# Four layers in one kernel: adapter preparation spread over the tile, and x3 transposed by DMA

## The chip, the cores and the metric

The kernel runs on one core of a Trainium2 chip. The core has TensorE (matrix products, results in PSUM), VectorE, ScalarE and GpSimd for elementwise work, and SyncE, which only issues DMAs. The metric is the device time of one execution in microseconds. The kernel before took 1396.12 us (median of 3 runs, 1396.05 to 1398.66). In names of instructions PE is TensorE, DVE is VectorE, ACT is ScalarE, POOL is GpSimd and SP is SyncE.

## What is computed

Sixty-four batches of 64 x 1024 values run through four layers with a residual sum after each. Layers 0 and 2 take one of 16 weight matrices by the batch's id; layers 1 and 3 have a fixed 1024 x 1024 matrix and a low-rank addition (layer 3 gated by the two best of eight experts).

```python
def reference(x, itok_B_0_15, itok_B_0_2, itok_B_0_7, ...):
    # L0
    x = x + einsum('bct,bcd->bdt', x, W0[itok_B_0_15])
    # L1
    x = x + x @ W1.T + 0.5 * (x @ lora_A[itok_B_0_2]) @ lora_B.T
    # L2
    x = x + einsum('bsi,boi->bso', x, weight[itok_B_0_15])
    # L3
    logits = x @ Wr.T + 5.0 * one_hot(itok_B_0_7)
    gates = softmax over the two largest logits, zero elsewhere
    x = x + x @ W.T + 2.0 * sum_e gates_e * (x @ A_e.T) @ B_e.T
    return x
```

The names are shortened; the softmax is written in words.

## The kernel before

Two batches make a tile of 128 rows, so there are 32 tiles. The batches are sorted by adapter id (the W2 weight of layer 2), so that a new adapter comes only 15 times after the first one. Weights and rows are kept as pairs of f16, a high and a low part, and each product is three passes (high by high, high by low, low by high). With 8 blocks of 128 input columns and two halves of 512 output columns a full product is 48 matmuls.

TensorE runs, for tile t: layer 1 of tile t (`layer1`: the projection onto the low-rank matrices L1144, the product L1152, in it the transposes of x3 of tile t-1, L1137, and of the low-rank operand, L1173, then its matmuls L1166); layer 3 of tile t-1 (`layer3`: projection, layer 0 of tile t+1, product, gated transposes L1213); layer 2 of tile t (`layer2`, L1259, or L1265 with 64 rows when the tile has two adapters). x1, x2 and x3 are the inputs of layers 1, 2 and 3. Between layers VectorE adds the product to the row tile (add_x2 L780, add_x3 L793, make_out L799), ScalarE takes the row maximum (L481), VectorE a power of two from it, ScalarE writes the high part into `parts` (L474) and VectorE the low part (L765). x1's and x2's parts are transposed by DMA into xT (ScalarE issues it, L507); x3's by TensorE into PSUM, from where ScalarE copies them (L494, L495).

The order on each engine is the order in which the code is written; semaphores tie the engines together, and each engine waits at an instruction for the counts it needs. Whatever stands behind a waiting instruction on the same engine waits with it.

A new adapter is prepared one tile ahead. Its 4 MB come in four chunks into `raw` (SyncE, L332); ScalarE runs a bound pass over each (`bound_adapter`, L437), which gives four partial maxima; VectorE joins them (L655), GpSimd takes the maximum over partitions (L408), VectorE forms the scale (L644 to L666), ScalarE writes four high chunks (L430) and VectorE four low chunks (L692) into one of the two slots of `w2`. All this begins in `tile_end(t)`, once layer 3 of tile t-1 is done (the bound passes write their unneeded output over xT[2]), and stands on ScalarE ahead of x3's row maximum. The last low chunks are made in the next tile.

During the preamble, before tile 1, the maxima over partitions are taken on TensorE: a transpose of the maxima to a row (L1124), a reduction on VectorE (L674), and a matmul with ones that casts the result to all partitions (L1126).

## Time and profile before

| | |
|---|---|
| median of 3 runs | 1396.12 us |
| the profiled execution | 1394.41 us |
| its span, first to last instruction | 1392.6 us |
| granted TensorE clock, mean | 0.982 |
| TensorE busy | 1291.4 us |
| VectorE busy | 677.0 us |
| ScalarE busy | 599.3 us |
| GpSimd busy | 9.3 us |

Busy times overlap, and a busy TensorE says little of how fast it runs; so the time is best read from the distance between the same instruction in two tiles, and from the idle time ahead of an instruction, which the timeline shows in brackets with what ended it. An arrow points from the instruction waited for to the one that waited. "issue" is idle time for which the trace shows no wait: register loads and branches fall there.

### The profile page before, as it was taken

What the parts mean: (1) busy time and instruction counts of PE and PEld (TensorE: products, weight loads), DVE (VectorE), ACT (ScalarE), POOL (GpSimd) and SP (SyncE); (2) the same over time, 40 slices, a digit from 0 to 9 for tenths busy, and PEclk for the clock granted to TensorE, in tenths of its full rate; (3) what the DMA queues carried; (4) which work ended last, traced back from release to release, by engine and by line L of the source; (5) the groups of instructions that cost most, each with busy time, mean ns of one, the idle gap of its engine ahead of it and who ended that gap; (6) DMA issues with size and microseconds to landing.
All of it is one profiled execution on the core that took longest, in us unless ns stands there. A gap on an engine that the chain in (4) does not pass through costs nothing.

```text
span 1392.6 us, 25113 instructions
## 1 busy us (share of the span) xinstructions
PE 1291.4 (93%) x7415; PEld 674.5 (48%) x7416; DVE 677.0 (49%) x1645; ACT 599.3 (43%) x724; POOL 9.3 (1%) x36
## 2 busy tenths in 40 slices
PE   3789999999999999999998998998999998999977
PEld 2345444554554554455444554554544554544534
DVE  5864357343536434463654536334436335436352
ACT  5752465226344226534566344226244226243441
POOL 0000000000000000000000000000000000000000
PEclk9889999999999999999999999999999999999999
DMA  7505350252351153425444351152442252532501
GB/s 285 190 1 161 85 177 20 61 182 46 75 168 38 39 182 106 121 61 173 144 116 112 66 177 34 42 182 46 117 126 48 45 165 56 162 71 61 166 16 31
DMA packets 153670, 144.64 MB, mean 104 GB/s; under 512 B 135632, under 2 KB 135760, under 8 KB 144432
## 3 DMA queue, kind: packets, MB, share of 16 engines
q1 hardware_dynamic: 26768, 112.36, 24.1%
q10 hardware_dynamic: 126880, 31.99, 12.6%
q8 instruction: 13, 0.21, 0.1%
q14 instruction: 9, 0.07, 0.0%
HBM read 95.57 MB, written 16.78 MB: 81 GB/s over the span
## 4 chain that ended last, share of the span: by engine, by line
issue 90%; POOLq 5%; PE 2%; DVE 1%; DVEq 0%; ACT 0%; POOL 0%; SPq 0%; DMA 0%; ACTq 0%
PE psY L1152 1%; POOLq L262 1%; POOLq L263 1%; POOLq L261 1%; PE psZ L1259 1%; POOLq L266 1%; POOLq L55 0%; POOLq L418 0%; DVEq L710 0%; POOLq L407 0%; POOL wall L408 0%; DMA consts<-in_consts 0%; ACT w L430 0%; SPq L359 0%; PE psS L1144 0%
## 5 line engine op out<-in xcount | busy, mean ns | idle before, releaser
L1152 PE MATMUL psY<-w,x1T 128*128 128x512 f16 x1584 | 366.0, 387 | 0.0
L1152 PE MATMUL psY<-w,x3T 128*128 128x512 f16 x1488 | 331.3, 379 | 1.0 <-DVE xs L780 0.9
L1259 PE MATMUL psZ<-w,x2T 128*128 128x512 f16 x1296 | 286.7, 381 | 5.0 <-DVEq L710 5.0
L1152 PEld LDWEIGHTS psY<-w,x1T 128*128 128x128 f16 x1584 | 155.6, 100 | 174.9 <-issue 13.5
L1152 PEld LDWEIGHTS psY<-w,x3T 128*128 128x128 f16 x1488 | 145.5, 98 | 180.0 <-issue 16.5
L1259 PEld LDWEIGHTS psZ<-w,x2T 128*128 128x128 f16 x1296 | 125.0, 98 | 160.7 <-issue 15.3
L692 DVE SCALAR_TENSOR_TENSOR w<-raw,wscale,w 128x2048 f32 (+1 forms) x64 | 147.8, 2349 | 43.0 <-ACT w L430 35.6
L765 DVE SCALAR_TENSOR_TENSOR parts<-xs,scale,parts 128x1024 f16<-128x1024 f32 x96 | 123.1, 1282 | 69.3 <-ACT parts L474 69.3
L430 ACT ACTIVATE w<-raw,wscale 128x2048 f32 (+1 forms) x64 | 126.2, 1996 | 52.9 <-DVE wscale L666 52.9
L474 ACT ACTIVATE parts<-xs,scale 128x1024 f16<-128x1024 f32 x96 | 110.2, 1148 | 60.5 <-DVE scale L732 60.5
L437 ACT ACTIVATE x3T<-raw 128x2048 bf16<-128x2048 f32 x60 | 114.6, 1910 | 34.0 <-issue 32.6
L780 DVE SCALAR_TENSOR_TENSOR xs<-psY,unscale,xs 128x1024 f32<-128x1024 f32 x32 | 41.1, 1284 | 127.9 <-PE psY L1166 117.2
L516 ACT CAST hgT<-psU 128x256 fp32r<-128x256 f32 x32 | 11.9, 372 | 193.5 <-PE psU L1213 191.6
L481 ACT ACTIVATE x3T<-xs 128x1024 bf16<-128x1024 f32 x30 | 31.7, 1057 | 147.5 <-DVE xs L793 147.5
L793 DVE SCALAR_TENSOR_TENSOR xs<-psZ,unscale,xs 128x1024 f32<-128x1024 f32 x32 | 41.1, 1283 | 102.7 <-DMA out<-xs 64.5
L1137 PE MATMUL psT<-identh,parts 128*128 128x128 f16 x560 | 41.3, 233 | 43.9 <-DVE parts L765 39.2
L644 DVE TENSOR_SCALAR flip<-rowmax 128x1 int32<-128x1 int32 x96 | 14.6, 153 | 125.3 <-ACT x1T L481 124.3
L655 DVE TENSOR_REDUCE wmax<-partmax 128x1 f32<-128x4 f32 (+1 forms) x20 | 3.1, 156 | 143.1 <-ACT x3T L437 140.1
L1144 PE MATMUL psS<-a,x1T 128*128 128x160 f16 (+1 forms) x792 | 63.1, 239 | 3.0 <-ACT x1T L499 2.4
L1144 PEld LDWEIGHTS psS<-a,x1T 128*128 128x128 f16 x792 | 58.7, 101 | 11.7 <-issue 3.1
L1111 PE MATMUL psZ<-xs,w 128*128 128x512 f32 x128 | 63.6, 620 | 0.9 <-DMA w<-in_W 0.9
L1137 PEld LDWEIGHTS psT<-identh,parts 128*128 128x128 f16 x560 | 36.4, 105 | 55.5 <-issue 51.8
(159 smaller groups left out, 971.1 us busy)
## 6 DMA issues: line engine op xcount, KB each, us to landing
raw<-in_W SPq DMA_DIRECT2D x64, 1024.0 KB, 6.5
xs<-in_x SPq DMA_DIRECT2D x64, 256.0 KB, 3.4
out<-xs SPq DMA_DIRECT2D x64, 256.0 KB, 3.0
w<-in_W SPq DMA_DIRECT2D x8, 1024.0 KB, 8.0
w<-in_W SPq DMA_DIRECT2D x64, 16.0 KB, 2.0
w<-in_A SPq DMA_DIRECT2D x1, 640.0 KB, 3.5
w<-in_A SPq DMA_DIRECT2D x1, 544.0 KB, 12.0
x3T<-in_B SPq DMA_DIRECT2D x1, 512.0 KB, 10.2
```

The source lines that it names most:

```text
L430: nc.scalar.activation(dst(at, m), src[:, at:m], ACT.Copy, scale=scale_ap).then_inc(done, 1)
L437: nc.scalar.activation(over[:, 0:m - at], src[:, at:m], ACT.Abs, accum_out=partmax[:, column:column + 1]).then_inc(partmax_ready, adds)
L474: nc.scalar.activation(parts[:, HI, :], (x1, x2, x3_of(u))[n], ACT.Copy, scale=scale[:, n:n + 1]).then_inc(hi_ready[n], 1)
L692: nc.vector.scalar_tensor_tensor(out=lo(c, m), in0=src[:, c:m], scalar=scale_ap, in1=hi(c, m), op0=ALU.mult, op1=ALU.subtract).then_inc(lo ...
L765: nc.vector.scalar_tensor_tensor(out=parts[:, LO, :], in0=src, scalar=scale[:, n:n + 1], in1=parts[:, HI, :], op0=ALU.mult, op1=ALU.subtra ...
L780: nc.vector.scalar_tensor_tensor(out=x2, in0=psY[:, :], scalar=unscale[:, 0:1], in1=x1, op0=ALU.mult, op1=ALU.add).then_inc(x_ready[1], 1)
L793: nc.vector.scalar_tensor_tensor(out=x3_of(u), in0=psZ[:, :], scalar=unscale[:, 1:2], in1=x2, op0=ALU.mult, op1=ALU.add).then_inc(x_ready[ ...
L1111: last = nc.tensor.matmul(psZ[:, cols], w0[:, :], xin[:, cols], start=True, stop=True)
L1137: last = nc.tensor.transpose(psT[:, part, k, :], parts[:, part, k * P:k * P + P], identh[:, :])
L1144: last = nc.tensor.matmul(psS[:, 0:n], xt[:, xp, k, :], w[:, wp, k * n:k * n + n], start=(k == 0 and i == 0), stop=(k == K - 1 and i == 2))
L1152: nc.tensor.matmul(psY[:, n * BANK:n * BANK + BANK], xt[:, xp, k, :], w[:, wp, k * D + n * BANK:k * D + n * BANK + BANK], start=(k == 0 an ...
L1259: last = nc.tensor.matmul(psZ[:, cols], xT[1][:, xp, k, :], weights2(v, wp, k, n), start=start, stop=stop)
```

## The change

Four edits.

1. Transposes. x3 is transposed by DMA too (but for tile 0 and the last tile), and SyncE issues all DMA transposes instead of ScalarE, each after waiting for the high and the low part. The two PSUM copies on ScalarE go, and so does the small copy that stood ahead of each DMA issue there.
2. Loads. The adapter's four chunks are loaded from ScalarE, at the start of a tile, instead of from SyncE.
3. Preparation. Of the four bound passes two stand behind x2's high part, one behind x1's row maximum, and one at the start of layer 2. The maximum over partitions goes by TensorE: its row transpose stands between the two halves of layer 2 and the cast behind six matmuls of the second half, in each tile whether an adapter comes or not. High chunks 0 and 1 and low chunk 0 come ahead of x3's sum, the rest behind x3's parts. A wait for layer 2's end is added ahead of the high chunks where the tile holds two adapters.
4. TensorE's order. The low-rank operand of layer 1 is transposed in the middle of the first half instead of at three quarters of the second, and the gated transposes of layer 3 stand behind two blocks of the second half instead of six.

The diff, without its small edits and blank lines:

```diff
@@ -317,20 +319,13 @@
                 load_x(u, lambda h: sp.value_load(batch[0:1, bass.ds(2 * u + h, 1)], min_val=0, max_val=B - 1))
                 load_w0(u, lambda h: sp.value_load(w0id[0:1, bass.ds(2 * u + h, 1)], min_val=0, max_val=W2.shape[0] - 1))
-            def load_adapter(u, which):
-                flag, r, ad = ((N_1, R_1, AD_1), (N_2, R_2, AD_2))[which]
-                n = sp.value_load(ctl[0:1, flag, bass.ds(u, 1)], min_val=0, max_val=1)
-                prior = sp.value_load(ctl[0:1, r, bass.ds(u, 1)], min_val=0, max_val=W2.shape[0] - 1)
-                a = sp.value_load(ctl[0:1, ad, bass.ds(u, 1)], min_val=0, max_val=W2.shape[0] - 1)
-                with sp.If(n > 0):
-                    for c in range(NCHUNK):
-                        cols = slice(c * WCHUNK, c * WCHUNK + WCHUNK)
-                        sp.wait_ge(whi_ready, split_before(prior) - NCHUNK + c + 1)
-                        sp.wait_ge(wlo_ready, split_before(prior) - NCHUNK + c + 1)
-                        sp.dma_start(raw[:, cols], W2[bass.ds(a, 1)].rearrange("a p n -> (a p) n")[:, cols]
-                                     ).then_inc(raw_loaded[c], 16)
+            def transpose_parts(n, u):
+                sp.wait_ge(hi_ready[n], u + 1)
+                sp.wait_ge(lo_ready[n], u + 1)
+                sp.sem_inc(transpose_due, 1)
+                sp.dma_start(xT_of(n, u)[:, :, :, :].rearrange("p a k n -> p (a k) n"),
+                             parts[:, :, :].rearrange("p a n -> p (a n)"), transpose=True).then_inc(xT_ready[n], 16)
             def load_first_adapter():
                 a = sp.value_load(ctl[0:1, AD_1, 0:1], min_val=0, max_val=W2.shape[0] - 1)
...
             sp.dma_start(b3raw, B3).then_inc(b3_loaded, 16)
             tile_loads(2)
-            load_adapter(2, 0)
+            transpose_parts(1, 1)
+            transpose_parts(0, 2)
             store(0)
             with sp.Fori(2, NT - 1) as t:
                 tile_loads(t + 1)
-                load_adapter(t, 1)
-                load_adapter(t + 1, 0)
+                transpose_parts(2, t - 1)
+                transpose_parts(1, t)
+                transpose_parts(0, t + 1)
                 store(t - 1)
-            load_adapter(NT - 1, 1)
+            transpose_parts(2, NT - 2)
+            transpose_parts(1, NT - 1)
             store(NT - 2)
             store(NT - 1)
@@ -498,14 +491,18 @@
                 act.wait_ge(xT_done[n], u + 1)
                 nc.scalar.copy(xT[n][:, HI], psT[:, HI]).then_inc(xT_ready[n], 8)
-            def transpose_parts(n, u):
-                act.wait_ge(lo_ready[n], u + 1)
-                nc.scalar.copy(waited[:, :], onecol[:, :])
-                act.drain()
-                act.dma_start(xT_of(n, u)[:, :, :, :].rearrange("p a k n -> p (a k) n"),
-                              parts[:, :, :].rearrange("p a n -> p (a n)"), transpose=True).then_inc(xT_ready[n], 16)
+            def load_adapter(prior, a):
+                for c in range(NCHUNK):
+                    cols = slice(c * WCHUNK, c * WCHUNK + WCHUNK)
+                    act.wait_ge(whi_ready, split_before(prior) - NCHUNK + c + 1)
+                    act.wait_ge(wlo_ready, split_before(prior) - NCHUNK + c + 1)
+                    act.dma_start(raw[:, cols], W2[bass.ds(a, 1)].rearrange("a p n -> (a p) n")[:, cols]
+                                  ).then_inc(raw_loaded[c], 16)
...
             act.wait_ge(fixed_lo, SMALL_CHUNKS + NCHUNK)
-            def tile_end(t, n, prior, slot):
+            def next_adapter(t):
+                n, prior, slot = new_adapter(act, t + 1, 0)
+                a = adapter_id(t + 1, 0)
+                mixed = act.value_load(ctl[0:1, VARIANT, bass.ds(t, 1)], min_val=0, max_val=3) >> 1
                 with act.If(n > 0):
-                    act.wait_ge(l3_done, t)
-                    bound_adapter(prior, over_x3T)
-                row_bound(2, t)
-                high_part(2, t)
-                with act.If(n > 0):
-                    high_adapter(prior, slot, [0, 1])
-                copy_transposed(2, t)
-                copy_lowT(t + 1)
-                with act.If(n > 0):
-                    high_adapter(prior, slot, [2])
-            n, prior, slot = new_adapter(act, 2, 0)
-            tile_end(1, n, prior, slot)
-            def tile_step(t, last):
-                n, prior, slot = new_adapter(act, t, 0)
-                second = has_second(act, t)
+                    load_adapter(prior, a)
+                return n, prior, slot, mixed
+            def x2_parts(t):
                 row_bound(1, t)
                 gate_exp(t - 1)
                 high_part(1, t)
+            def tile_step(t, n, prior, slot, mixed):
+                x2_parts(t)
                 with act.If(n > 0):
-                    high_adapter(prior, slot, [3])
-                transpose_parts(1, t)
-                second_adapter(t, second)
+                    bound_adapter(prior, over_x1T, [0, 1])
                 copy_hgT(t - 1)
-                if last:
-                    row_bound(2, t)
-                    high_part(2, t)
-                    copy_transposed(2, t)
-                    return
-                n, prior, slot = new_adapter(act, t + 1, 0)
                 row_bound(0, t + 1)
+                with act.If(n > 0):
+                    act.drain()
+                    bound_adapter(prior, over_x1T, [2])
                 high_part(0, t + 1)
-                transpose_parts(0, t + 1)
-                tile_end(t, n, prior, slot)
+                with act.If(n > 0):
+                    act.wait_ge(l3_done, t)
+                    bound_adapter(prior, over_x3T, [3])
+                    act.wait_ge(l2_done, mixed + t)
+                    high_adapter(prior, slot, [0, 1])
+                row_bound(2, t)
+                high_part(2, t)
+                copy_lowT(t + 1)
+                with act.If(n > 0):
+                    high_chunks(slot, [2, 3])
+            tile_step(1, *next_adapter(1))
             with act.Fori(2, NT - 1) as t:
-                tile_step(t, False)
-            tile_step(NT - 1, True)
+                second_adapter(t)
+                tile_step(t, *next_adapter(t))
+            second_adapter(NT - 1)
@@ -676,8 +670,22 @@
                 dve.wait_ge(wcast_done, i + 1)
                 weight_scale_of(i, psU[:, CAST_AT:CAST_AT + 1], col)
-            def weight_scale_end(prior, slot):
+            def next_scale(t, n, prior, slot):
+                with dve.If(n > 0):
+                    weight_max(at_adapter(prior), 0)
+                dve.drain().then_inc(tmax_ready, 1)
+                dve.wait_ge(trow_done, t)
+                nc.vector.tensor_reduce(wrow[:, :], psU[0:1, ROW_AT:ROW_AT + P], X, ALU.max).then_inc(trowmax_ready, 1)
+                with dve.If(n > 0):
+                    dve.wait_ge(tcast_done, t)
+                    dve.sem_inc(wall_ready, 1)
+                    weight_scale_of(at_adapter(prior), psU[:, CAST_AT:CAST_AT + 1], slot + SLOT)
+                    adapter_low(prior, slot, [0])
...
-                second_adapter(t, second)
-                if last:
-                    row_unscale(1, t)
-                    add_x3(t, False)
-                    row_scale(2, t)
-                    split_low(2, t)
-                    make_out(t - 1)
-                    return
+            def tile_step(t):
+                x2_and_gates(t)
                 add_x1(t + 1)
+                n, prior, slot = new_adapter(dve, t + 1, 0)
                 row_unscale(1, t)
                 row_scale(0, t + 1)
                 split_low(0, t + 1)
                 make_out(t - 1)
-                tile_end(t)
-            def tile_end(t):
-                n, prior, slot = new_adapter(dve, t + 1, 0)
-                with dve.If(n > 0):
-                    weight_max(at_adapter(prior), 0)
+                next_scale(t, n, prior, slot)
                 add_x3(t, False)
                 make_low(t + 1)
                 row_scale(2, t)
                 split_low(2, t)
                 with dve.If(n > 0):
-                    weight_scale_end(prior, slot)
-                    adapter_low(prior, slot, range(NCHUNK // 2))
+                    adapter_low(prior, slot, range(1, NCHUNK))
+                second_adapter(t + 1)
@@ -1187,15 +1175,22 @@
                 if tiles_before == 2:
                     pe.wait_ge(out_ready, t - 1)
-                product(xT[0], w1, 0, range(K))
-                transposes(2, t - 1)
-                product(xT[0], w1, 1, BEFORE)
-                if tiles_before == 2:
-                    pe.wait_ge(hgT_copied, t - 1)
+                if tiles_before == 1:
+                    product(xT[0], w1, 0, range(K))
+                    transposes(2, 0)
+                    product(xT[0], w1, 1, range(K))
+                    low_transpose(t)
+                    for n in range(HALVES):
+                        low_rank1(t, n)
+                    return
+                product(xT[0], w1, 0, FIRST)
+                pe.wait_ge(hgT_copied, t - 1)
                 low_transpose(t)
-                product(xT[0], w1, 1, AFTER)
-                low_rank1(t)
+                product(xT[0], w1, 0, SECOND)
+                low_rank1(t, 0)
+                product(xT[0], w1, 1, range(K))
+                low_rank1(t, 1)
             def projection3(v, x2_next=True):
                 pe.wait_ge(xT_ready[2], v * 16 + 16)
@@ -1233,9 +1228,9 @@
                         pe.wait_ge(fixed_hi, SMALL_CHUNKS + c + 1)
                         pe.wait_ge(fixed_lo, SMALL_CHUNKS + c + 1)
                     product(xT[2], w3, 0, blocks_of(c))
-                product(xT[2], w3, 1, BEFORE)
+                product(xT[2], w3, 1, range(0, 2))
                 gated_transposes(v)
-                product(xT[2], w3, 1, AFTER)
+                product(xT[2], w3, 1, range(2, K))
                 if first:
                     pe.wait_ge(b3_ready, 1)
@@ -1246,11 +1241,22 @@
                 at = (slot * 2 + part) * WN + k * D + n * BANK
                 return w2[:, at:at + BANK]
-            def layer2_half(variant, n):
+            def next_row(t):
+                pe.wait_ge(tmax_ready, t)
+                nc.tensor.transpose(psU[0:1, ROW_AT:ROW_AT + P], wmax[:, 0:1], ident).then_inc(trow_done, 1)
+            def next_cast(t):
+                pe.wait_ge(trowmax_ready, t)
+                nc.tensor.matmul(psU[:, CAST_AT:CAST_AT + 1], ones[:, :], wrow[:, :], start=True, stop=True
+                                 ).then_inc(tcast_done, 1)
+            def layer2_half(t, variant, n, adapter_next):
                 for v in range(4):
                     with pe.If(variant == v):
                         for k in range(K):
+                            if n == 1 and k == 2 and adapter_next:
@@ -1294,8 +1300,10 @@
                 if x1_next:
                     pe.wait_ge(x_ready[0], t + 2)
-                layer2_half(variant, 0)
-                layer2_half(variant, 1)
+                layer2_half(t, variant, 0, x1_next)
+                if x1_next:
+                    next_row(t)
+                layer2_half(t, variant, 1, x1_next)
             pe.wait_ge(same_ready, 1)
```

TensorE in the loop, layer 1 of the kernel before (x1T products, the transposes of x3, the low-rank operand lowp):

```order
L1144 MATMUL psS<-a,x1T 128x160 x24
L1152 MATMUL psY<-w,x1T 128x512 x24
L1134 REGISTER_ALU
L1137 MATMUL psT<-identh,parts 128x128 x16
L1152 MATMUL psY<-w,x1T 128x512 x18
L1172 REGISTER_ALU
L1173 MATMUL psU<-consts,lowp 96x128
L1152 MATMUL psY<-w,x1T 128x512 x6
L1166 MATMUL psY<-b,lowT 128x512 x2
```

The same place after the change, in the last tile's code, which is that of the loop:

```order
L1133 MATMUL psS<-a,x1T 128x160 x24
L1141 MATMUL psY<-w,x1T 128x512 x12
L1162 MATMUL psU<-consts,lowp 96x128
L1141 MATMUL psY<-w,x1T 128x512 x12
L1155 MATMUL psY<-b,lowT 128x512
L1141 MATMUL psY<-w,x1T 128x512 x24
L1155 MATMUL psY<-b,lowT 128x512
```

The sixteen transposes are gone, and the operand's transpose comes after 12 instead of 42 matmuls.

ScalarE after the change, from x1's row maximum on in a tile of the loop (bound passes read raw and write partmax; the high chunks write w):

```order
L474 ACTIVATE x1T,rowmax<-xs 128x1024
L603 COMPARE_AND_BRANCH
L442 ISA
L429 ISA
L430 ACTIVATE x1T,partmax<-raw 128x2048
L603 UNCONDITIONAL_BRANCH
L466 ISA
L467 ACTIVATE parts<-xs,scale 128x1024
L607 COMPARE_AND_BRANCH
L442 ISA
L429 ISA
L430 ACTIVATE x3T,partmax<-raw 128x2048
```

Before, all four bound passes stood behind x1's high part and ahead of x3's row maximum. Now one does, with two high chunks behind it.

VectorE after the change, around x3's sum (L800; the low chunks are L700):

```order
L660 TENSOR_SCALAR wscale<-wflip 128x1
L694 REGISTER_ALU
L695 REGISTER_ALU
L699 ISA
L700 ISA
L700 SCALAR_TENSOR_TENSOR w<-raw,wscale,w 128x2048
L680 UNCONDITIONAL_BRANCH
L799 REGISTER_ALU
L800 SCALAR_TENSOR_TENSOR xs<-psZ,unscale,xs 128x1024
```

Before, the scale and all low chunks stood behind x3's low part. Now the scale and the first low chunk are ahead of x3's sum.

## Rows read from the trace of the kernel before

**Rows 1.** The page's busy time: us (share of the span) xinstructions.
```profile
PE 1291.4 (93%) x7415; PEld 674.5 (48%) x7416; DVE 677.0 (49%) x1645; ACT 599.3 (43%) x724; POOL 9.3 (1%) x36
```

**Rows 2.** TensorE's waits: us in total, times, longest.
```profile
PE psT L1137 <- DVE parts L765: 39.2, 15, 2.8
PE psY L1166 <- ACT lowT L512: 14.0, 11, 1.6
```

**Rows 3.** The page's costliest groups, the bound passes over the adapter's chunks.
```profile
L437 ACT ACTIVATE x3T<-raw 128x2048 bf16<-128x2048 f32 x60 | 114.6, 1910 | 34.0 <-issue 32.6
```

**Rows 4.** Timeline, TensorE, 620 to 703: start, duration, idle time before it.
```profile
620.33 1.83 PE L1144 MATMUL psS<-a,x1T 128*128 128x160 f16 x24
622.00 5.34 PE L1152 MATMUL psY<-w,x1T 128*128 128x512 f16 x24
627.18 1.06 PE L1137 MATMUL psT<-identh,parts 128*128 128x128 f16 x16
628.07 4.05 PE L1152 MATMUL psY<-w,x1T 128*128 128x512 f16 x18
...
633.82 1.59 PE L1144 MATMUL psS<-a,x3T 128*128 128x136 f16 x24
...
637.02 9.23 PE L1152 MATMUL psY<-w,x3T 128*128 128x512 f16 x42
...
649.00 10.53 PE L1259 MATMUL psZ<-w,x2T 128*128 128x512 f16 x48
659.37 1.82 PE L1144 MATMUL psS<-a,x1T 128*128 128x160 f16 x24
...
669.01 1.41 PE L1137 MATMUL psT<-identh,parts 128*128 128x128 f16 x16 [2.63 <-DVE parts L765]
670.22 5.42 PE L1152 MATMUL psY<-w,x1T 128*128 128x512 f16 x18
...
702.94 1.82 PE L1144 MATMUL psS<-a,x1T 128*128 128x160 f16 x24
```

**Rows 5.** Timeline, TensorE, the same projection in tile 2 and the last.
```profile
123.29 1.82 PE L1144 MATMUL psS<-a,x1T 128*128 128x160 f16 x24
...
1320.75 1.82 PE L1144 MATMUL psS<-a,x1T 128*128 128x160 f16 x24
```

**Rows 6.** Timeline, VectorE, 623 to 678.
```profile
623.38 0.19 DVE L815 TENSOR_TENSOR lowp<-low,lowp 128x32 fp32r<-128x32 f32 x1
...
625.19 1.29 DVE L765 SCALAR_TENSOR_TENSOR parts<-xs,scale,parts 128x1024 f16<-128x1024 f32 x1 [1.06 <-ACT parts L474]
...
669.98 0.15 DVE L644 TENSOR_SCALAR wflip<-wall 128x1 int32<-128x1 int32 x1 [1.21 <-POOL wall L408]
...
673.09 4.61 DVE L692 SCALAR_TENSOR_TENSOR w<-raw,wscale,w 128x2048 f32 x2 [2.37 <-ACT w L430]
```

**Rows 7.** DMA issues of the page: times, median us to landing.
```profile
x1T<-parts ACTq DMA_TRANSPOSE x30, 4.4
```

**Rows 8.** Timeline, TensorE, at 52 us: row and cast of a maximum.
```profile
52.19 0.27 PE L1124 MATMUL psU<-consts,wmax 128*1 128x128 f32 x1 [1.41 <-DVE wmax L655]
52.83 0.38 PE L1126 MATMUL psU<-wrow,ones 1*128 1x1 f32 x2 [0.37 <-DVE wrow L674]
```

**Rows 9.** Timeline, ScalarE, 646 to 675.
```profile
646.50 0.37 ACT L516 CAST hgT<-psU 128x256 fp32r<-128x256 f32 x1 [6.80 <-PE psU L1213]
648.45 1.06 ACT L481 ACTIVATE x1T<-xs 128x1024 bf16<-128x1024 f32 x1 [1.57 <-issue]
...
670.89 3.89 ACT L430 ACTIVATE w<-raw,wscale 128x2048 f32 x2 [3.44 <-DVE wscale L666]
```

**Rows 10.** Timeline, TensorE, a layer 2 with two adapters in one tile.
```profile
736.36 10.55 PE L1265 MATMUL psZ<-w,x2T 128*64 128x512 f16 x96
```

**Rows 11.** Timeline, TensorE, the last tile's layer 2.
```profile
1350.96 12.83 PE L1259 MATMUL psZ<-w,x2T 128*128 128x512 f16 x48 [4.96 <-DVEq L710]
```

**Rows 12.** DMA queues from 675 to 693 us: packets, MB, share of 16 engines.
```profile
q1 hardware_dynamic: 484, 3.57, 53.8%
q10 hardware_dynamic: 2080, 0.52, 15.6%
```

93 lines of the change are left out of this document (45 added, 48 removed).

## The prediction

> **What bounds the kernel now.** I read the page's shares first, then TensorE's waits, then TensorE's timeline of one tile with and one without an adapter, then VectorE's and ScalarE's timelines of the same stretches, last the DMAs. The reader is to see that TensorE is the bound (93% of the span busy, [rows 1]) and that nearly all its idle time has one cause: 15 times it waits for x3's low part before it transposes x3 (39.2 us) and 11 times for lowT soon after (14.0 us) [rows 2]. Fifteen is the number of adapters prepared inside the loop: ScalarE's bound pass stands there 60 times, four chunks each [rows 3].
>
> The two kinds of tile stand in [rows 4]. A tile without preparation goes from projection to projection in 659.37 - 620.33 = 39.04 us, with no wait. The next one, whose x3 had to queue behind four bound passes on ScalarE, takes 702.94 - 659.37 = 43.57: 2.63 us of wait at the transposes, and the 18 matmuls behind them take 5.42 us where they took 4.05 before. Between the first and the last row of [rows 5] lie 29 tiles and 1197.46 us. Of these 14 hold such a wait and 15 don't: (1197.46 - 15 x 39.04) / 14 = 43.70, so a preparation costs 4.66 us of TensorE's time. The 15th falls behind the last row.
>
> **x3's transposes leave TensorE.** They displace 628.07 - 627.18 = 0.89 us of each tile [rows 4], 30 times (tile 0's and the last tile's stay). I take the place of the saving as full, since TensorE has no other slack. In their place a DMA must bring x3T by the end of layer 1. With P as the start of a tile's layer 1 projection: x3's low part ends at 625.19 + 1.29 - 620.33 = P + 6.15 [rows 6]. A transpose by DMA takes 4.4 us from issue to landing [rows 7]; the issue follows the low part by some 0.27 (an estimate: ScalarE's place holder copy and drain took about that, SyncE needs neither). That is P + 10.8. It is needed at 633.82 - 620.33 - 0.89 = P + 12.6. Slack 1.8 us: hidden. If that cover is gone every late us is paid in full, since the projection of x3 is the next thing on TensorE.
>
> **Two small operations come in each tile**, the row and the cast of the maximum, inside layer 2. At 52 us the cast starts 0.64 us after the row, with VectorE's reduction between [rows 8]; now half of layer 2's column block 1 lies between: 6 matmuls, 1.3 us at (659.37 - 649.00) / 48 each [rows 4]. So the chain is hidden and only the operations' own time counts. Bounds: 0 (overlapped like the small low transpose) to 0.27 + 0.38 = 0.65 [rows 8]. I take 0.35. Normal tile: 39.04 - 0.89 + 0.35 = 38.50. VectorE now waits each tile for TensorE's row in the middle of layer 2, but what is queued behind it, x3's sum, needs layer 2's end anyway: nothing.
>
> **The preparation spread out.** Bound passes (1.91 us each [rows 3]) now stand three beside layer 3 and one at the start of layer 2, where ScalarE waited for hgT before; the gated transposes also come four blocks, 12 x 0.22 = 2.6 us, earlier, which starts x1's chain earlier by that. The fourth pass waits for layer 3's end, S, ends with its readout at about S + 2.2 (an estimate), and VectorE's output sum of 1.3 us is over by then; the row of the maximum is due at half of layer 2's 10.37 us, S + 5.2. Hidden, 2.5 us to spare.
>
> What is late next is found by following the chain on. Cast done: S + 5.2, the row's 0.1, the 6 matmuls' 1.3 and 0.4 for the cast, S + 7.0. From the scale's first step on VectorE to the first high pass on ScalarE 670.89 - 669.98 = 0.9 us, and the low pass starts 2.2 after the high one and takes 2.3 [rows 6, 9]: chunk 0's low part ends at S + 12.4, and it now stands ahead of x3's sum on VectorE. Layer 2 ends at S + 10.37 + 0.35 = S + 10.7, which is P, so x3's sum starts at P + 1.7 instead of about P + 0.2: 1.5 us late. Three things hang on that.
> (a) The low-rank operand: ready at P + 3.24 in the normal tile (623.38 + 0.19) [rows 6], now P + 4.75. Its transpose moved to the middle of product half 0: 622.00 - 620.33 + 12 x 0.22 = P + 4.3. TensorE waits 0.5 us.
> (b) x3T: P + 7.65 + 0.27 + 4.4 = P + 12.3, against P + 13.1 with (a). Hidden by 0.8.
> (c) x2: three low passes follow x3's low part, 7.65 + 3 x 2.3 = P + 14.6, then x2's sum 1.3: P + 15.9. TensorE needs it at 637.02 - 633.82 = 3.2 after layer 1's end, P + 16.3. Hidden by 0.4.
> So a preparation costs 0.5 us instead of 4.66. The bounds: 0 (all fits) and 2.6 (a wait of the size of the old one).
>
> One tile is different. Where the tile itself mixes two adapters, ScalarE must wait for layer 2's end before it writes the other slot. There is one that is mixed and also prepares (the 64-row matmuls at 736 us [rows 10]; the next tile brings a new adapter by the order of the ids). High starts at P + 0.2, low 0 ends P + 4.7, the low-rank operand comes at P + 7.7: 3.5 us of wait, 3.0 more than the others, once.
>
> **Loads from ScalarE.** Four issues per adapter, in a gap where ScalarE waits for x2. Behind another preparation (4 of 15) it stands blocked until the last low pass, P + 14.6, still before x2. No cost. The loads' place in time is what matters, and is the first rival.
>
> **The end.** The last layer 2 waited 4.96 us for the adapter's low passes [rows 11]; these are done a tile stage earlier now, but x2's own chain, late by (c), ends there too. Between 0 and 4.96; I take 1.
>
> **Sum**: 30 x (39.04 - 38.50) = 16.2; 15 x (4.66 - 0.5) = 62.4; mixed tile -3.0; the end 1. That is 76.6 us. The profiled execution took 1394.41 us (span 1392.6): 1317.8, and the median of the runs lies 1.7 above it, at 1396.12: 1319.5.
>
> **Rivals.**
> *Spread but late (C).* One of the slacks above, 0.4 and 0.8 us, is not there: x2 or x3T comes 1 to 3 us late in every preparing tile. For it: three chains with under 1 us each, and branches and register loads that the timeline shows only as "issue". Against it: in the normal tile all are free. Price 15 x 1.7 = 25: 1345.
>
> *Loads against transposes (B).* ScalarE issues the loads after the lowT copy, near P + 4.9, and six register loads. Three of these took 648.45 - 646.50 = 1.95 us [rows 9], so the loads are issued at P + 8.8 or later, while x3T's packets move up to about P + 10.5. Only 11 of the 15 preparations are so; the four others come later. In [rows 12] the transpose's 2080 packets are 130 to each of 16 engines in 15.6% of 18 us, 2.8 us, 0.022 each; the load's 484 are 30 to an engine in 9.7 us, 0.32 each. Were time shared evenly, an overlap of 0.5 us would make x3T 0.5 late: nothing. Were packets taken in turn, each of the 23 small packets left could wait for a large one: up to 7.4 us late, 5.6 beyond the slack. No row has both in flight at once. For one third of that, 1.9 us x 11, the time is 1340.
> The Trainium skill, DMA: Bandwidth & Descriptors, section Queues, rings and completion order, says that a DMA engine goes round the queues packet by packet, so the row of ScalarE's loads and that of SyncE's transposes would take turns; by that rule every overlap counts in large packets, and no run here shows it yet.
> *The same, in full (B+).* If the loads begin with the transpose, it can't land before most of the four chunks have moved: 4 x 2.7 = 10.8 us more less the 1.8 slack, 9.0 x 11 = 99: 1418, slower than before. It decides from 7 us of late landing per preparation on (76.6 / 11). Against it: the register loads hold the issue back.
> *Not removed.* That the 15 waits stay as they are, so that only the 16 us of the transposes come: 1380. Against it: four bound passes no longer stand between layer 2 and x3.
>
> **Chances.** Forecast 0.58, own range 1304 to 1332 (operations free and no new wait; 1 us more in each preparation). C 0.19. B 0.16. B+ 0.03. Not removed 0.04. Cases within 0.2% (2.8 us, about what can be told from no change) have no mechanism of their own: 0.01. Slower 0.03, the rest faster. The range with 8 in 10 reaches from 1304, where the added operations and waits cost nothing, to 1350, over C and B's middle.
>
> **What would show it.** TensorE's projections in normal tiles 38.5 us apart; no transposes of x3 between them; after a preparing tile about 39.0 and a wait under 1 us at the low transpose. x3T's landing: 4.4 us in all tiles says that B is wrong, a maximum of 7 or more with waits at x3's projection that it is right. Waits for x2's sum at layer 3's product would be C. Wrong from the root would be a wait at the row or cast in layer 2, which I cost at nothing.

## The result and the profile after

The changed kernel takes 1326.41 us (median of 4 runs, 1325.67 to 1327.22). The kernel before took 1396.09 beside it (1394.50 to 1398.66). The ratio is 0.950, with a 95% interval of 0.949 to 0.952: 5.0% or 70 us faster. The forecast was 1319.5, 7 us too low, with a range of 1304 to 1350.

The page of the profile after, the busy times (engine, us, share of the span, instructions):

```profile
span 1323.9 us, 22846 instructions
...
PE 1265.8 (96%) x7025; PEld 648.3 (49%) x7026; DVE 681.2 (51%) x1673; ACT 528.7 (40%) x607; POOL 0.3 (0%) x6
```

Against [rows 1] ScalarE has lost 71 us of work and TensorE's share has gone from 93 to 96%. The span is 68.7 us shorter, while TensorE's busy time is only 25.6 lower: more went in idle time than in work. What TensorE waits for (us in all, times, longest):

```profile
PE psZ L1265 <- DMA x2T<-parts: 5.0, 4, 3.3
...
PE psU L1162 <- DVE lowp L822: 2.9, 1, 2.9
...
PE psZ L1271 <- DMA x2T<-parts: 1.1, 1, 1.1
```

The 39.2 us at x3's low part and the 14.0 at lowT [rows 2] are gone. New, and small, are waits for x2T, the DMA transpose of x2 that layer 2 needs. TensorE's timeline (start, duration, in brackets the idle time and who ended it) shows a tile from its first row to the first of the next with the row and the cast in layer 2, then the first rows of three more tiles between the two longest waits:

```profile
633.10 1.82 PE L1133 MATMUL psS<-a,x1T 128*128 128x160 f16 x24
...
661.83 5.35 PE L1265 MATMUL psZ<-w,x2T 128*128 128x512 f16 x24 [0.53 <-DMA x2T<-parts]
667.02 0.27 PE L1246 MATMUL psU<-consts,wmax 128*1 128x128 f32 x1
...
668.52 0.38 PE L1250 MATMUL psU<-wrow,ones 1*128 1x1 f32 x2
...
672.72 1.82 PE L1133 MATMUL psS<-a,x1T 128*128 128x160 f16 x24
...
720.61 0.31 PE L1162 MATMUL psU<-consts,lowp 128*96 128x128 f32 x1 [2.89 <-DVE lowp L822]
...
755.33 1.82 PE L1133 MATMUL psS<-a,x1T 128*128 128x160 f16 x24
...
794.01 1.82 PE L1133 MATMUL psS<-a,x1T 128*128 128x160 f16 x24
...
832.95 1.82 PE L1133 MATMUL psS<-a,x1T 128*128 128x160 f16 x24
...
1284.11 10.53 PE L1265 MATMUL psZ<-w,x2T 128*128 128x512 f16 x48 [3.30 <-DMA x2T<-parts]
```

The distance between two projections of x1 is the time of a tile. It is 38.68 us in a tile without preparation (755.33 to 794.01; 39.04 before). Where a preparation stands alone and layer 2 isn't mixed it is 38.94 to 38.96 (794.01 to 832.95; 43.5 to 43.9 in the same tiles before). The tile from 633.10 to 672.72, 39.62, has a wait for x2T in it. The one wait of 2.89 at the low-rank operand comes behind the mixed layer 2 of a tile that also prepares: 42.03. Over all 14 preparing tiles between the rows that [rows 5] compares, the mean is 39.53 (43.70 before).

### The profile page after: what moved, and what is told of

Same layout as the page of the kernel before. It is cut to its first block, busy times and chain, and to the rows that moved or that the text cites. A ratio compares the mean times of both kernels' runs of the same rounds, so it can differ in the third digit from the quotient of the medians.

```text
span 1323.9 us, 22846 instructions
## 1 busy us (share of the span) xinstructions
PE 1265.8 (96%) x7025; PEld 648.3 (49%) x7026; DVE 681.2 (51%) x1673; ACT 528.7 (40%) x607; POOL 0.3 (0%) x6
## 4 chain that ended last, share of the span: by engine, by line
PE 70%; issue 6%; DVE 5%; ACT 4%; DVEq 4%; ACTq 3%; DMA 3%; SPq 0%
PE psY L1141 34%; PE psZ L1265 21%; PE psS L1133 4%; PE psY L1155 3%; PE psZ L1271 3%; DMA x2T<-parts 3%; DVEq L717 2%; PE psZ L1100 2%; DVE xs L800 1%; ACT parts L467 1%; ACT x3T L474 1%; DVE w L700 1%; DVE xs L787 1%; ACTq L526 1%; DVEq L268 1%
## 5 line engine op out<-in xcount | busy, mean ns | idle before, releaser
L1141 PE MATMUL psY<-w,x1T 128*128 128x512 f16 x1584 | 357.9, 380 | 0.0
L1265 PE MATMUL psZ<-w,x2T 128*128 128x512 f16 x1296 | 291.7, 379 | 5.0 <-DMA x2T<-parts 5.0
L1141 PEld LDWEIGHTS psY<-w,x1T 128*128 128x128 f16 x1584 | 152.4, 98 | 174.8 <-issue 9.6
L1265 PEld LDWEIGHTS psZ<-w,x2T 128*128 128x128 f16 x1296 | 122.3, 98 | 151.4 <-issue 12.8
L700 DVE SCALAR_TENSOR_TENSOR w<-raw,wscale,w 128x2048 f32 (+1 forms) x64 | 147.7, 2346 | 39.1 <-ACT w L423 39.1
L474 ACT ACTIVATE x2T<-xs 128x1024 bf16<-128x1024 f32 x31 | 32.7, 1056 | 235.7 <-DVE xs L787 230.2
L787 DVE SCALAR_TENSOR_TENSOR xs<-psY,unscale,xs 128x1024 f32<-128x1024 f32 x32 | 41.1, 1284 | 115.0 <-PE psY L1155 104.5
L800 DVE SCALAR_TENSOR_TENSOR xs<-psZ,unscale,xs 128x1024 f32<-128x1024 f32 x32 | 41.0, 1281 | 95.4 <-PE psZ L1265 78.8
L430 ACT ACTIVATE x1T<-raw 128x2048 bf16<-128x2048 f32 x45 | 85.7, 1905 | 4.8 <-issue 3.6
L679 DVE TENSOR_REDUCE wrow<-psU 1x1 f32<-1x128 f32 x30 | 8.4, 279 | 101.5 <-PE psU L1246 101.5
L1155 PE MATMUL psY<-b,hgT 128*128 128x512 f32 x192 | 55.9, 426 | 0.0
L806 DVE SCALAR_TENSOR_TENSOR xs<-psY,unscale,xs 128x1024 f32<-128x1024 f32 x32 | 41.0, 1281 | 18.4 <-PE psY L1155 18.4
```

The source lines that it names most:

```text
L430: nc.scalar.activation(over[:, 0:m - at], src[:, at:m], ACT.Abs, accum_out=partmax[:, column:column + 1]).then_inc(partmax_ready, adds)
L474: nc.scalar.activation(over, (x1, x2, x3_of(u))[n], ACT.Abs, scale=2.0 ** -MEAN, accum_out=rowmax[:, n:n + 1]).then_inc(bound_ready[n], 1)
L700: nc.vector.scalar_tensor_tensor(out=lo(c, m), in0=src[:, c:m], scalar=scale_ap, in1=hi(c, m), op0=ALU.mult, op1=ALU.subtract).then_inc(lo ...
L787: nc.vector.scalar_tensor_tensor(out=x2, in0=psY[:, :], scalar=unscale[:, 0:1], in1=x1, op0=ALU.mult, op1=ALU.add).then_inc(x_ready[1], 1)
L1141: nc.tensor.matmul(psY[:, n * BANK:n * BANK + BANK], xt[:, xp, k, :], w[:, wp, k * D + n * BANK:k * D + n * BANK + BANK], start=(k == 0 an ...
L1155: last = nc.tensor.matmul(psY[:, n * BANK:n * BANK + BANK], lhsT, b[:, n * BANK:n * BANK + BANK], start=False, stop=(i == len(terms) - 1))
```

## The experiments

All times are medians, all ratios are to the kernel before as it ran beside the experiment, with 95% intervals. "Tile" is the distance between x1's projections.

**Does either part do it alone?** First the kernel before with x3 transposed by DMA, and nothing else:

```diff
 # SyncE, each tile, after tile_loads(t + 1)
+                transpose_x3(t - 1)   # waits for x3's high and low part
 # ScalarE, tile_end
-                copy_transposed(2, t)
...
 # TensorE, layer1
-                transposes(2, t - 1)
+                if tiles_before == 1:
+                    transposes(2, t - 1)
```

> The kernel before with one part of the change alone: x3 transposed by DMA, issued by SyncE; preparation, GpSimd's maximum and TensorE's order as before. My theory: the transposes give 0.89 us a tile, and the preparation's wait does not go, it moves: x3T now comes in time, but the lowT copy stands on ScalarE behind two high chunks that end 15.4 us after layer 2's end, and TensorE wants it at 12.2. So a wait of about 3.4 us at the low-rank matmul in 15 tiles, none at the transposes, normal tiles 38.15 us apart: 30 x 0.89 + 15 x 1.2 = 45 less than before, 1351 us. Rival (the gain comes with x3's transposes alone, the spreading adds little): 15 waits gone too, 1396 - 27 - 62 = 1307 to 1330 us.

It took 1392.29 us (1389.91 to 1394.34; ratio 0.998, 0.997 to 0.999), where the kernel before took 1394.82 beside it: 2.5 us gained. The waits for x3's low part are gone, and one of nearly the same size has come at the copy of the transposed low-rank operand, which stands on ScalarE behind two high passes. TensorE's wait for it:

```profile
PE psY L1175 <- ACT lowT L522: 52.7, 16, 4.2
```

In TensorE's timeline one such wait with the projection of x3 behind it, and this projection in a tile without preparation:

```profile
1048.29 0.85 PE L1175 MATMUL psY<-b,lowT 96*128 96x512 f32 x2 [2.67 <-ACT lowT L522]
1048.94 2.94 PE L1153 MATMUL psS<-a,x3T 128*128 128x136 f16 x24
...
1088.62 1.59 PE L1153 MATMUL psS<-a,x3T 128*128 128x136 f16 x24
```

The stretch behind the wait (columns: stretch, length, busy us of PE, PEld, DVE, ACT and POOL with counts, PEclk, DMA share, GB/s):

```profile
1048.30:1051.60 3.30, 3.30 (x26) 2.94 (x27) 2.71 (x2) 1.84 (x1) 0.00 (x0) 0.57 0.00 0
```

The theory was right on which wait comes and wrong on the time (1351). It took 3.4 us for a preparation; in this kernel's rows a preparation costs 5.7 (43.88 on average less 38.15). Behind 2.67 us of idling the projection of x3 takes 2.94 instead of 1.59 us, at a granted clock of 0.57 over the stretch shown, so mostly at the 1.2 GHz level. [Rows 4] had the same pattern (5.42 us for matmuls that took 4.05), and it was in the 4.66 of a preparation. The theory also had 38.15 us for every other tile. Four of the 15 take 38.1 to 38.2; the rest take 38.5 to 40.9, many with short waits for x2T or for the gated operand's copy.

Then the other half: the change, with x3's transposes on TensorE and their two PSUM copies on ScalarE behind copy_lowT.

```diff
+                transposes(2, t - 1)       # TensorE, between layer 1's halves
-                transpose_parts(2, t - 1)  # SyncE
                 copy_lowT(t + 1)           # ScalarE
+                copy_transposed(2, t)
                 with act.If(n > 0):
                     high_chunks(slot, [2, 3])
```

> The changed kernel with x3's transposes back on TensorE, between the two halves of layer 1's product, and the two PSUM copies back on ScalarE behind the lowT copy. My theory: 0.9 us more in each of 30 tiles, no wait at them since x3's low part is ready 7.2 us after layer 2's end and they stand at 7.3; ScalarE's copies push the last high chunks 2 us back, so x2 comes 0 to 0.5 late in preparing tiles: 1326 + 27 + up to 8 = 1353 to 1361 us. Rival (the transposes were hidden work that cost less than they displaced, the spreading gave nearly all): under 1340 us.

1402.61 us (1399.47 to 1403.72; ratio 1.005, 1.004 to 1.007): slower than before. The tile without preparation is 39.57 = 38.68 + 0.89, as expected, but preparing tiles take 42.1 to 48.4. Where TensorE waits now:

```profile
PE psY L1140 <- DVE xs L786: 34.9, 16, 3.5
```

The timeline of one such tile, ScalarE's rows and TensorE's at the wait:

```profile
972.29 1.01 ACT L485 COPY x3T<-psT 128x1024 f16<-128x1024 f16 x1 [2.52 <-PE psT L1125]
973.20 1.02 ACT L486 COPY x3T<-psT 128x1024 f16<-128x1024 f16 x1
974.10 3.90 ACT L421 ACTIVATE w<-raw,wscale 128x2048 f32 x2
...
982.98 8.34 PE L1140 MATMUL psY<-w,x3T 128*128 128x512 f16 x30 [2.10 <-DVE xs L786]
```

ScalarE stands still for 2.52 us until TensorE has transposed, copies for 2, and only then splits the last two chunks. VectorE's low passes follow, x2's sum stands behind them, and TensorE waits for it. Its thirty matmuls behind that wait take 8.34 us, 6.65 in a tile without it. My expectation (1353 to 1361) had looked at the 0.89 us of TensorE and not at ScalarE's order. The next run has the same work with the copies behind those two passes (the edit against the run just shown):

```diff
                 copy_lowT(t + 1)
-                copy_transposed(2, t)
                 with act.If(n > 0):
                     high_chunks(slot, [2, 3])
+                copy_transposed(2, t)
```

> As the run with x3's transposes back on TensorE (1402.6 us), but ScalarE's PSUM copies stand behind the last two high chunks instead of ahead of them. Theory: there the high chunks waited for TensorE's transposes and 2 us of copies, the last low chunk came some 3 us late and so x2's sum. With the copies behind, the chunks are on time and only the transposes' 0.9 us in 30 tiles are left: 1326 + 27 = 1353, up to 1360 us. Rival (x2 is late there because of TensorE's or VectorE's order, not the copies): stays above 1390.

1359.94 us (1357.04 to 1361.29; ratio 0.974, 0.972 to 0.976), tiles 39.57 without a preparation and 39.85 to 39.89 with one that stands alone, and the waits for x2's sum inside the loop gone. Two copies and their wait put in another place are worth 43 us. Against this kernel the DMA gives 1359.9 - 1326.4 = 33.5 us: 30 x 0.89 = 26.7 of it are TensorE's transposes. About 4 of the other 7 stand in five tiles in which this kernel waits 1.0 to 1.9 us just ahead of layer 2, in four of them for x2T; why that is later here no run shows.

And could the first experiment be mended by moving lowT ahead? The kernel before, x3 by DMA, the low-rank operand transposed between the halves and its copy ahead of three high passes:

```diff
+                copy_lowT(t + 1)
                 with act.If(n > 0):
-                    high_adapter(prior, slot, [0, 1])
-                copy_transposed(2, t)
-                copy_lowT(t + 1)
-                with act.If(n > 0):
-                    high_adapter(prior, slot, [2])
+                    high_adapter(prior, slot, [0, 1, 2])
...
```

> The kernel before with two parts of the change: x3 by DMA from SyncE, and the low-rank operand transposed earlier (here between the halves of layer 1's product) with its copy on ScalarE ahead of the high chunks. Preparation not spread: four bound passes ahead of x3, GpSimd's maximum, loads by SyncE. Theory A (spreading is needed): x3's low part ends 9.4 us after layer 2, x3T lands at 14.0 and is wanted at 12.6, so 1.4 us of wait for x3T in 15 tiles, and the chunks made after x2 collide with it: 1322 us at best, 1322 to 1340. Theory B (the two parts are enough, because the preparation was never too long, only in the wrong place before one copy): x3T in time or under 0.5 us late, 1305 to 1315 us. Theory C (the later high chunks push x2's parts and the waits move on again): above 1350.

It can't: 1404.37 us (1397.08 to 1409.16; ratio 1.005, 1.003 to 1.007). TensorE's waits are now these:

```profile
PE psY L1159 <- DVE xs L787: 52.3, 15, 4.7
...
PE psS L1151 <- DMA x3T<-parts: 15.9, 15, 1.5
```

One of them in TensorE's timeline:

```profile
1058.36 1.89 PE L1159 MATMUL psY<-w,x3T 128*128 128x512 f16 x4 [3.31 <-DVE xs L787]
```

And the stretch right behind it (columns as above), four matmuls in 1.89 us, at half the clock:

```profile
1059.00:1061.00 2.00, 2.00 (x6) 0.70 (x5) 1.81 (x12) 1.62 (x4) 0.00 (x0) 0.50 0.00 0
```

Four bound passes ahead of x3 make the whole chain late. Whichever consumer is served first, the next one waits: x3's transposes before, lowT in the first experiment, x2's sum in this one. The waits went only in kernels whose chain ahead of x3 is shorter. Edit 2 (the loads from ScalarE) and edit 4 (TensorE's order) were not taken back alone.

**What do the row and the cast cost?** Each doubled on its own, in every tile:

```diff
+                nc.tensor.transpose(psU[0:1, ROW_AT:ROW_AT + P], wmax[:, 0:1], ident)
                 nc.tensor.transpose(psU[0:1, ROW_AT:ROW_AT + P], wmax[:, 0:1], ident).then_inc(trow_done, 1)
```

> The changed kernel with the row transpose of the maximum done twice in each tile (same data, same place). Row and cast together cost 0.53 us a tile (38.68 against 39.04 - 0.89). Theory: it is the operations' own time, so a second row adds 0.1 to 0.25 us in 30 tiles, 3 to 7 us. Rival (the cost is a break in the stream of matmuls, paid once however many stand there): 0 to 2 us.

> The changed kernel with the cast of the maximum done twice in each tile. Theory (own time): 0.2 to 0.35 us in 30 tiles, 6 to 10 us more; together with the second row's cost this should make 16 us. Rival (a break in the stream, paid once): 0 to 2 us.

1329.33 (ratio 0.953, 0.951 to 0.954) and 1333.06 us (0.955, 0.954 to 0.957). The tile without preparation goes from 38.68 to 38.80 and to 38.90: a row costs 0.12, a cast 0.22. The pair costs more than these 0.34. In [rows 4] the tile minus the transposes is 39.04 - 0.89 = 38.15, and three kernels below that have neither row nor cast show 38.16; so it is 38.68 - 38.16 = 0.52, and 0.2 is paid once per tile beside the operations' own time. That this is the break in the row of large matmuls is an inference.

**The loads.** Do the loads delay x2's transpose? Here each loads 64 columns of its 2048, so the later layers 2 don't use the adapter's new weights:

```diff
-                    act.dma_start(raw[:, cols], W2[...][:, cols]
+                    part = slice(c * WCHUNK, c * WCHUNK + 64)
+                    act.dma_start(raw[:, part], W2[...][:, part]
```

> The changed kernel with each adapter load cut from 2048 to 64 columns of a chunk (1/32 of the bytes); the rest of raw keeps the first adapter's values, so layer 2's weights are not the new adapter's. All operations and waits stay. Theory: in the four preparations that follow another one, x2's transpose (8.0 us from issue to landing instead of 4.3) is held up by the 4 MB in flight. Then all transposes land in 4.2 to 4.5 us, TensorE's four waits for x2T in the loop (0.5, 0.7, 0.5, 1.1 us) go, and so 2.8 us of the time; the last tile's 3.3 stays. Rival (x2 itself comes late there, or SyncE's issue takes long for another reason): landing stays near 8, the waits stay.

1324.29 us (1323.79 to 1327.24; ratio 0.948, 0.947 to 0.950). From issue to landing all DMA transposes of SyncE took, in the change:

```profile
DMA to landing us min/median/max: 4.2/4.3/8.6
```

And with the small loads:

```profile
DMA to landing us min/median/max: 4.2/4.3/5.9
```

TensorE's waits for x2T are gone but for the last tile's (3.3 us, as in the change), and the tiles that had held them take 38.95 to 38.98, the one with a mixed layer 2 39.36. So the loads make x2T late. They do so in every tile that loads: in the change x2's transpose lands in 6.2 to 8.6 us in all of them and in 4.3 elsewhere, here in 4.3 in all but one (5.9). But TensorE waits only in a preparation that loads for the next one. The four waits were 2.8 us; the medians are 2.1 apart, and their ranges overlap, so the trace shows this and the times alone do not. In the profile the tile behind the mixed layer 2 takes 43.49 instead of 42.03. Its wait for the low-rank operand has the same 2.89 us as in the change, but the twelve matmuls behind it take 4.44 instead of 2.75 us.

Can the collision be avoided by a later issue? Chunks 2 and 3 were loaded only after the first two bound passes.

```diff
                 with act.If(n > 0):
-                    load_adapter(prior, a)
+                    load_adapter(prior, a, [0, 1])
...
                     bound_adapter(prior, over_x1T, [0, 1])
+                    load_adapter(prior, a, [2, 3])
```

> The changed kernel with the adapter's loads split: chunks 0 and 1 issued at the tile's start, 2 and 3 after the first two bound passes. Theory: at x2's transpose only half as much is queued, so it lands in about 5 to 6 us instead of 8 in the four preparations that follow another, waits for x2T there fall under 0.3 us, 1 to 3 us less in all. Rival (each small packet of the transpose waits for a large one for as long as any load is in flight, so the later loads only collide later): landing 7 to 8 us, and the third bound pass waits too: the same or 1 to 4 us more.

1331.60 us (1328.70 to 1333.45; ratio 0.954, 0.952 to 0.955), 5 us worse than the change. Transposes land within 6.0 us, but in the four tiles in question ScalarE now waits for its chunk, and TensorE for the row of the maximum:

```profile
663.16 1.91 ACT L430 ACTIVATE x1T<-raw 128x2048 bf16<-128x2048 f32 x1 [2.69 <-DMA raw<-in_W]
...
669.15 0.27 PE L1247 MATMUL psU<-consts,wmax 128*1 128x128 f32 x1 [1.04 <-DVEq L678]
```

**Is TensorE the right place for the maximum?** The change, with GpSimd's maximum over partitions at the same place in VectorE's order, and no row and cast:

```diff
-                dve.drain().then_inc(tmax_ready, 1)
-                dve.wait_ge(trow_done, t)
-                nc.vector.tensor_reduce(wrow[:, :], psU[0:1, ROW_AT:ROW_AT + P], X, ALU.max).then_inc(trowmax_ready, 1)
...
+                    dve.wait_ge(wall_ready, prior)
+                    weight_scale_of(at_adapter(prior), wall[:, 0:1], slot + SLOT)
                     adapter_low(prior, slot, [0])
```

> The changed kernel with the maximum over partitions back on GpSimd, at the same place of VectorE's and ScalarE's order; no row and no cast on TensorE. Theory: normal tiles fall to 38.15 us (16 less in all), but GpSimd's way takes 6.7 us from the joined maxima to the scale (663.3 to 670.0 in the kernel before) and ends 2.2 us after the cast did; what was slack of 0 to 0.5 then becomes about 2 us of wait at the low-rank transpose in 15 preparing tiles, 30 more: 1326 + 14 = 1340 us. Rival (the way over GpSimd is hidden inside layer 2 as that over TensorE is): 1310 us.

1358.60 us (1355.93 to 1363.51; ratio 0.974, 0.972 to 0.976). The tile without preparation is 38.16, those with one 41.2 to 43.2. TensorE's wait:

```profile
PE psU L1159 <- DVE lowp L819: 40.4, 15, 3.2
```

One of the fifteen in its timeline:

```profile
650.05 0.32 PE L1159 MATMUL psU<-consts,lowp 128*96 128x128 f32 x1 [2.96 <-DVE lowp L819]
650.20 4.44 PE L1138 MATMUL psY<-w,x1T 128*128 128x512 f16 x12
```

Again the wait was foreseen (2 us; 2.7 came on average) and its second price was not: the twelve matmuls behind it take 4.44 us, 2.75 in the rows of after. But nothing says that chunk 0's low pass must stand ahead of x3's sum. So GpSimd's maximum again, with that low pass behind the low-rank operand, and only one high pass ahead of x3's row maximum:

```diff
 # ScalarE
-                    high_adapter(prior, slot, [0, 1])
+                    high_adapter(prior, slot, [0])
...
-                    high_chunks(slot, [2, 3])
+                    high_chunks(slot, [1, 2, 3])
 # VectorE
-                    adapter_low(prior, slot, [0])   # ahead of x3's sum
...
                 row_scale(2, t)
+                with dve.If(n > 0):
+                    adapter_low(prior, slot, [0])
```

> As the run with GpSimd's maximum, and the order mended for it: one high chunk instead of two ahead of x3's row maximum, and low chunk 0 behind the low-rank operand instead of ahead of x3's sum. Theory: x3's sum follows layer 2 at once, the low chunks still end before layer 1 does, so no wait in preparing tiles and 38.15 us in normal ones: 1307 us, 19 less than the change. Rival (three low chunks plus one push x2 beyond layer 1's end): 1 to 2 us in 15 tiles, 1322 to 1337 us.

1319.27 us (1318.50 to 1320.38; ratio 0.944, 0.943 to 0.946), faster than the change. Preparing tiles take 39.04 to 41.80 as x2's sum, behind the low passes, is late by a little each time (16 waits for it, 16.0 us, the longest 2.1) and, in four of them, x2T as well. The last step moves one of these passes away: the fourth low pass goes behind the gates of the next tile, and the fourth chunk's load behind the first two bound passes. The second adapter's branch, with its flag, moves along.

```diff
 # VectorE, start of the next tile
                 x2_and_gates(t)
...
+                    with dve.If(n > 0):
+                        adapter_low(prior, slot, [3])
+                    second_adapter(t, second)
...
-                    adapter_low(prior, slot, range(1, NCHUNK))
-                second_adapter(t + 1)
+                    adapter_low(prior, slot, range(1, NCHUNK - 1))
 # ScalarE
-                    load_adapter(prior, a)
+                    load_adapter(prior, a, [0, 1, 2])
...
                     bound_adapter(prior, over_x1T, [0, 1])
+                    load_adapter(prior, a, [3])
```

> The run with GpSimd's maximum and low chunk 0 late (1319.3 us), with the fourth low chunk moved behind the gates of the next tile, and the fourth chunk's load behind the first two bound passes. There 16 waits for x2's sum were left, 1.0 us each. Theory: these go, preparing tiles cost 38.2 to 38.5 us, and x2T's collision with the loads gets smaller: 1319 - 15 = 1304 us, to 1309. Rival (the x1 chain behind the fourth low chunk and the later load make new waits, as split loads did): 1312 to 1325 us.

**1307.37 us** (1306.04 to 1308.54; ratio 0.936, 0.935 to 0.938): 19 us or 1.4% faster than the change, and the fastest of all. TensorE's rows:

```profile
624.56 1.82 PE L1143 MATMUL psS<-a,x1T 128*128 128x160 f16 x24
...
662.72 1.82 PE L1143 MATMUL psS<-a,x1T 128*128 128x160 f16 x24
...
677.09 1.59 PE L1143 MATMUL psS<-a,x3T 128*128 128x136 f16 x24 [1.21 <-DMA x3T<-parts]
```

The tile takes 38.16 us with or without a preparation (38.38 with one and a mixed layer 2). How much of this is the pass and how much the branch no run separates. What is left are the four preparations that follow another, 40.1 to 40.4 each, with a wait of up to 1.2 for x3T. It isn't the loads this time: the transpose lands in 4.3 us there as elsewhere, but x3's low part is late. VectorE's rows in such a tile (it starts at 662.72), then in a preparation that stands alone (781.43), and the issue in the first:

```profile
646.10 2.35 DVE L697 SCALAR_TENSOR_TENSOR w<-raw,wscale,w 128x2048 f32 x1 [0.38 <-issue]
657.07 0.15 DVE L652 TENSOR_REDUCE wmax<-partmax 128x1 f32<-128x4 f32 x1
671.41 1.27 DVE L769 SCALAR_TENSOR_TENSOR parts<-xs,scale,parts 128x1024 f16<-128x1024 f32 x1
...
773.46 0.16 DVE L652 TENSOR_REDUCE wmax<-partmax 128x1 f32<-128x4 f32 x1
787.97 1.27 DVE L769 SCALAR_TENSOR_TENSOR parts<-xs,scale,parts 128x1024 f16<-128x1024 f32 x1
...
x3T<-parts SPq DMA_TRANSPOSE x1, 4.3
```

The maxima are joined 5.7 us ahead of the tile's start instead of 8.0, and x3's low part starts 8.7 instead of 6.5 behind it. The moved low pass (the first row) stands ahead of x1's sum in the tile after its preparation, and only in these four cases is that a tile which prepares again; that it is the cause is read from the order and not tested.

## Why the prediction was right, and where it missed

**What bounds the kernel, and what goes.** Right. The two waits of [rows 2] have gone from the loop, and preparing tiles are 4.2 us shorter on average (43.70 to 39.53). "Not removed" is out. "Spread but late" is not what happened either: it had 1 to 3 us in every preparing tile, and a preparation that stands alone costs 0.3.

**x3's transposes.** Right at 0.89 per tile (39.57 against 38.68 with them put back) and in the claim that the DMA is hidden: x3T lands in 4.3 us and TensorE never waits for it.

**Row and cast.** Hidden chain, right: no wait at either. Size wrong: 0.35 was taken, 0.52 came, within the bounds of 0 to 0.65. Over the 29 tiles whose distance I compare, 0.18 x 29 = 5.2 us of the miss; this is its largest part.

**A preparation, 0.5.** Alone it costs 0.27 (38.95 - 38.68), and not where I put it. (a) The low-rank operand isn't late, but for the mixed tile. (b) x3T isn't either. (c), called hidden by 0.4, is what is late, by a quarter of a us. VectorE's rows of such a tile (P is 794.01), and TensorE's product of layer 3 in it and in the tile ahead, which has no preparation (P is 755.33):

```profile
795.73 1.28 DVE L800 SCALAR_TENSOR_TENSOR xs<-psZ,unscale,xs 128x1024 f32<-128x1024 f32 x1
...
801.14 6.87 DVE L700 SCALAR_TENSOR_TENSOR w<-raw,wscale,w 128x2048 f32 x3
808.73 1.28 DVE L787 SCALAR_TENSOR_TENSOR xs<-psY,unscale,xs 128x1024 f32<-128x1024 f32 x1 [0.72 <-issue]
...
771.13 6.64 PE L1141 MATMUL psY<-w,x3T 128*128 128x512 f16 x30
...
810.07 6.65 PE L1141 MATMUL psY<-w,x3T 128*128 128x512 f16 x30
```

x3's sum starts at P + 1.7, as forecast. x2's sum starts at P + 14.7 and ends at P + 16.0, where P + 15.9 was forecast. What was wrong is when TensorE needs it: P + 15.8 (the row at 771.13), not P + 16.3. The 16.3 had the 0.5 us of (a) in it, and (a) didn't come, so the slack of 0.4 went with it. The 0.72 of "issue" ahead of x2's sum is by its place a register load and branch, the second adapter's flag, which has moved there; the working had no term for it, and the low passes ended earlier than it said (P + 14.0, not P + 14.6).

**The mixed tile.** The wait stands at the instruction named. 3.5 us in all were forecast, 42.03 - 38.68 = 3.35 came; of it 2.89 is the wait, for which 3.5 stood.

**The end and the start.** From the last projection of the compared 29 tiles to the end of the span the kernel takes 64.4 us, 71.9 before; 5.7 were in the sum for that stretch and 7.5 came. The last layer 2's wait went from 4.96 to 3.30, and its 48 matmuls from 12.83 [rows 11] to 10.53, a term that the sum did not have. The first of these projections starts at 125.80, 2.5 us later than in [rows 5]; I had no term for it. 0.6 of it is there a tile earlier (81.21 against 80.59); the rest comes in the tile before 125.80, where the wait for x2's sum is 1.80, 0.92 before. I haven't tested why.

**Loads from ScalarE: "No cost". This is the step that failed.** It said that a load behind another preparation is issued only at P + 14.6 and thus before x2 is needed, and stopped there. It didn't ask what is in flight when x2's transpose is issued. In the first tile of that kind (P is 164.48) the loads are issued at P + 13.7 and x2's transpose at P + 20.4, while they still move. ScalarE's issue and SyncE's (start, and how long each stood at it):

```profile
178.21 2.27 ACTq L501 DMA_DIRECT2D raw<-in_W  x4
...
184.85 5.95 SPq L327 DMA_TRANSPOSE x2T<-parts  x1
```

The DMA queues from 184 to 192 us (packets, MB, share of 16 engines), and the issue with its us to landing:

```profile
q10 hardware_dynamic: 340, 2.39, 76.0%
q1 hardware_dynamic: 1922, 0.49, 28.5%
...
x2T<-parts SPq DMA_TRANSPOSE x1, 7.9
```

The DMA engines are full (the two shares add up to all of their time), the loads (q10) take 76%, and the transpose (q1) lands in 7.9 instead of 4.3 us. Its packets take 0.285 x 8 x 16 / 1922 = 0.019 us each, 0.022 in [rows 12], where no load was in flight with it: they are not slower, so most of the 7.9 must be time in which they wait for a turn. That makes four waits, 0.49, 0.68, 0.53 and 1.13 us, 2.8 in all, and small loads remove them. It is the mechanism of rival B at x2T, where I had put it at x3T. In the eleven that follow no other preparation x2's transpose meets the loads too, but in the tile shown next it is issued 2.0 us earlier (P + 18.4) and lands in 6.7, which is in time. x3's transpose doesn't meet them:

```profile
594.41 1.83 PE L1133 MATMUL psS<-a,x1T 128*128 128x160 f16 x24
...
600.64 1.95 SPq L327 DMA_TRANSPOSE x3T<-parts  x1
...
604.90 2.30 ACTq L501 DMA_DIRECT2D raw<-in_W  x4
...
612.80 4.61 SPq L327 DMA_TRANSPOSE x2T<-parts  x1
```

x3's transpose is issued at P + 6.2 and has landed when the loads come at P + 10.5. The forecast, P + 8.8 or later, took 1.95 us for three register loads; 0.37 of that is the operation ahead of them, and with the 1.57 that are left the same working gives P + 8.0. B's worst price, a large packet ahead of every small one, is refuted by the rows above: while 1922 / 16 = 120 small packets passed on an engine, 340 / 16 = 21 large ones did, not 120. The Trainium skill, DMA: Bandwidth & Descriptors, section Queues, rings and completion order, has the engines go round the queues by packets of several descriptors. The trace agrees that both queues move on together; whether the profile's packets are those units no run here shows.

**The mixed tiles, not in the sum.** Four tiles have a mixed layer 2, and each holds a preparation. Three take 39.36 to 39.39; the fourth, 40.58, has the wait of 1.13 in it too. About 0.3 of this is the preparation, and 0.35 is layer 2 itself: 243.50 - 232.26 = 11.24 from its start to the next projection, against 282.20 - 271.31 = 10.89 in a plain one. Without row and cast, in the kernel before and in the fastest, these are 10.48 and 10.37. So row and cast cost 0.76 among the half-height matmuls and 0.52 among the others; I haven't tried the two apart there.

**The balance.** Forecast span 1392.6 - 76.6 = 1316.0, measured 1323.9, so 7.9 to explain: row and cast 5.2; start 2.5; preparations, mixed tiles and x2T together 12.0 (1133.7 for 29 tiles, less 29 x 38.68) where 14 x 0.5 + 3.0 = 10.0 was the sum, 2.0; the end -1.8. These make 7.9. The low price of a preparation that stands alone and the missed loads and mixed tiles partly cancel, so the total alone would have shown none of them. That the sum came within 7 us is in this part luck.
